# The low-rank normalizer: eight buffered z tiles, and Ln and Exp on ScalarE in place of reciprocals on VectorE

**Trace summary.** How to read it: one execution, slowest core, us unless ns; L and a number is a source line. 1 busy time by engine, 2 the same in 40 slices (tenths; PEclk the granted TensorE clock), 3 DMA queues, 4 the chain that set the end, 5 groups by cost and what they waited for, 6 DMA issues and landing times.

```text
span 2345.9 us, 32437 instructions; the slowest of 8 cores (2327.8 to 2345.9 us)
## 1 busy us (share of the span) xinstructions
PE 1430.5 (61%) x10320; PEld 810.3 (35%) x10400; DVE 1436.8 (61%) x2000; ACT 687.0 (29%) x960; POOL 119.2 (5%) x137
## 2 busy tenths in 40 slices
PE   0088786877868688686952354474636548364564
PEld 0034333343333333333421133161514417162351
DVE  0265684848758485785845838375573736647375
ACT  0043241422324142242412223141413315142241
POOL 0001010010100101010100000000000000000000
PEclk9999797888878799887965677686868769686786
DMA  8610412204032130412227040220403021040300
GB/s 150 114 59 23 135 46 81 99 11 143 28 97 84 37 135 10 135 46 66 79 62 172 10 125 20 94 51 0 145 0 126 19 90 55 0 136 10 117 20 36
DMA packets 75229, 168.08 MB, mean 72 GB/s; under 512 B 38080, under 2 KB 38208, under 8 KB 69952
## 3 DMA queue, kind: packets, MB, share of 16 engines
q1 hardware_dynamic: 59632, 100.98, 14.1%
q0 software_dynamic: 15440, 65.02, 10.2%
HBM read 113.55 MB, written 67.11 MB: 77 GB/s over the span
## 4 chain that ended last, share of the span: by engine, by line
PE 40%; DVE 25%; DMA 14%; issue 10%; ACT 7%; SPq 1%; DVEq 1%; POOL 0%; ACTq 0%; POOLq 0%
DVE s_zb L1012 9%; PE PS L539 5%; PE PS L596 5%; PE PS L567 5%; PE PS L465 5%; DVE s_cv L280 4%; PE PS L888 3%; DMA s_p<-p_sp 3%; PE PS L937 3%; PE PS L1045 2%; PE PS L892 2%; PE PS L940 2%; PE PS L1048 2%; PE PS L626 2%; DMA s_vr<-vt_sp 2%
## 5 line engine op out<-in xcount | busy, mean ns | idle before, releaser
L465 PE MATMUL PS<-s_xnfm,s_wq 128*128 128x512 bf16 x1504 | 359.7, 398 | 40.3 <-ACT s_qk L488 32.5
L280 DVE SCALAR_TENSOR_TENSOR s_cv<-s_vh,s_cw,s_cv 128x512 bf16<-128x512 bf16 x384 | 324.8, 846 | 42.7 <-DVE s_cv L280 2.8
L908 DVE RECIPROCAL s_rr<-PS 128x512 f32<-128x512 f32 x64 | 214.9, 3358 | 125.4 <-PE PS L892 125.2
L955 ACT ACTIVATE s_er<-PS,s_con 128x768 bf16<-128x768 f32 (+5 forms) x256 | 226.1, 886 | 162.6 <-PE PS L940 162.6
L937 PE MATMUL PS<-s_q,s_kr 128*128 128x128 bf16 x1288 | 185.2, 230 | 109.1 <-DMA s_q<-q_sp 90.6
L465 PEld LDWEIGHTS PS<-s_xnfm,s_wq 128*128 128x128 bf16 x1536 | 154.8, 102 | 243.7 <-issue 79.6
L1012 DVE RECIPROCAL s_zb<-s_zb 128x1024 f32<-128x1024 f32 x32 | 209.6, 6551 | 36.7 <-ACT s_zb L1007 36.7
L940 PE MATMUL PS<-s_id,s_mlog 128*128 128x128 bf16 x1288 | 185.8, 230 | 0.0
L937 PEld LDWEIGHTS PS<-s_q,s_kr 128*128 128x128 bf16 x1288 | 132.6, 103 | 115.5 <-issue 113.6
L1018 PE MATMUL PS<-s_fq,s_kvb 128*128 128x512 bf16 x32 | 18.5, 579 | 245.9 <-DVE s_h L1029 214.6
L888 PE MATMUL PS<-s_er,s_vr 128*128 128x128 bf16 x1288 | 118.1, 224 | 76.6 <-ACT s_er L955 44.1
(11 more groups left out here) (100 smaller groups left out, 1849.6 us busy)
## 6 DMA issues: line engine op xcount, KB each, us to landing
s_xa<-x SPq DMA_DIRECT2D x32, 512.0 KB, 4.8
s_xb<-x SPq DMA_DIRECT2D x32, 512.0 KB, 4.0
p_sp<-s_p POOLq DMA_DIRECT2D x32, 512.0 KB, 4.6
s_p<-p_sp SPq DMA_DIRECT2D x32, 512.0 KB, 8.7
y<-s_p SPq DMA_DIRECT2D x32, 512.0 KB, 3.8
q_sp<-s_qk POOLq DMA_DIRECT2D x8, 1024.0 KB, 4.2
k_sp<-s_qk POOLq DMA_DIRECT2D x8, 1024.0 KB, 4.2
vt_sp<-s_vt POOLq DMA_DIRECT2D x8, 1024.0 KB, 8.6
```

Source lines behind the costliest of these rows:

```text
L280: cinc(e.scalar_tensor_tensor(s1_cv[:, ch, :], src, s_cw[:, ch, j:j + 1], s1_cv[:, ch, :], ALU.mult, ALU.add))
L465: last = e.matmul(bank(bsel, 0, 512), s1_wq[:, kc, 128 * m:128 * (m + 1)], s1_xnfm[:, kc, 1:513], start=(kc == 0), stop=(kc == 7), skip_gr ...
L908: cinc(e.reciprocal(s2_rr[:, 512 * half:512 * half + 512], PS[:, 512 * (6 + half): 512 * (6 + half) + 512]))
L955: return e.activation(s2_er[:, eslot, 0:128 * n], src, AF.Exp, bias=s_con[:, 0:1], scale=s_con[:, 1:2])
```

**Old kernel.**

| | before |
|---|---|
| time, median of 2 runs | 2389.13 us (2347.28 and 2430.97) |
| the profiled execution's own time | 2347.6 us |
| span of its slowest core | 2345.9 us (cores 2327.8 to 2345.9) |
| TensorE matmul busy | 1430.5 us (61%) |
| VectorE busy | 1436.8 us (61%) |
| ScalarE busy | 687.0 us (29%) |
| chain that ended last | TensorE 40%, VectorE 25%, DMA 14%, issue 10%, ScalarE 7% |
| largest line in that chain | VectorE s_zb L1012, 9% |
| granted TensorE clock, mean | 0.803 to 0.814 of full speed |

**Computes.**

```python
fq = elu(qh) + 1.0
fk = elu(kh) + 1.0
kv = einsum('bhsd,bhse->bhde', fk, vh)
z = einsum('bhsd,bhd->bhs', fq, fk.sum(2))
low = einsum('bhsd,bhde->bhse', fq, kv) / (z[..., None] + 1e-06)
h = (tele + conv_h + low).transpose(0, 2, 1, 3).reshape(b, s, c)
return h @ Wo
```

**Patch.** The z buffer grows from two tiles of 512 columns to eight. All four pairs of z tiles are made and copied first; the 1e-6 moves from the copies to the next step. One Ln over 128x4096 (with 1e-6 as bias), then one Exp over the same with scale -1, both in place on ScalarE, give 1/(z + 1e-6) for all heads. The numerators are then made head by head, in alternating banks 4 and 5, each followed by its multiplication and addition on VectorE. A column of the constants holds the scale -1.

```diff
-    cvals = np.zeros((128, 4), np.float32)
+    cvals = np.zeros((128, 8), np.float32)
+    cvals[:, 4] = -1.0
...
-    s_con = ap_("s_con", [128, 4], F32)
+    s_con = ap_("s_con", [128, 8], F32)
...
-    s2_zb = a2("s2_zb", [128, 2, 512], F32)
+    s2_zb = a2("s2_zb", [128, 8, 512], F32)
...
         lown = {}
+        zev = {}
         for hp in range(4):
             h0, h1 = 2 * hp, 2 * hp + 1
 
@@ -994,42 +996,40 @@
                                 start=True, stop=True, skip_group_check=True)
             wts = [("dve", fq_done), ("pe", tele_done[att_i(4 * st + 3, 7)])]
             if hp >= 1:
-                wts.append(("act", zev1))
+                wts.append(("act", zev[hp - 1]))
             W("tensor", z_fn, waits=wts, inc="pe")
             zmm = pl.val["pe"]
 
-            zwts = [("pe", zmm)]
-            if hp >= 1:
-                zwts.append(("dve", lown[h1 - 2]))
-            W("scalar", (lambda: lambda e: e.activation(
-                s2_zb[:, 0, :], bank(0, 0, 512), AF.Identity, bias=s_con[:, 2:3]))(),
-                waits=zwts, inc="act")
-            W("scalar", (lambda: lambda e: e.activation(
-                s2_zb[:, 1, :], bank(1, 0, 512), AF.Identity, bias=s_con[:, 2:3]))(),
-                waits=list(zwts), inc="act")
-            zev1 = pl.val["act"]
-
-            W("vector", (lambda: lambda e: e.reciprocal(
-                s2_zb[:].rearrange("p s t -> p (s t)"), s2_zb[:].rearrange("p s t -> p (s t)")))(),
-                waits=[("act", zev1), ("dve", lown[h0 - 2] if hp >= 1 else 0)], inc="dve")
-            zrec = pl.val["dve"]
-
-            def lmm_fn(e, h0=h0, h1=h1):
-                e.matmul(bank(4, 0, 512), s2_kvb[:, h0, :], s2_fq[:, h0, :],
-                         start=True, stop=True, skip_group_check=True)
-                return e.matmul(bank(5, 0, 512), s2_kvb[:, h1, :], s2_fq[:, h1, :],
+            W("scalar", (lambda h0: lambda e: e.copy(s2_zb[:, h0, :], bank(0, 0, 512)))(h0),
+              waits=[("pe", zmm)], inc="act")
+            W("scalar", (lambda h1: lambda e: e.copy(s2_zb[:, h1, :], bank(1, 0, 512)))(h1),
+              waits=[("pe", zmm)], inc="act")
+            zev[hp] = pl.val["act"]
+
+        zbf = s2_zb[:].rearrange("p s t -> p (s t)")
+        W("scalar", lambda e: e.activation(zbf, zbf, AF.Ln, bias=s_con[:, 2:3]),
+          waits=[("act", zev[3])], inc="act")
+        lnv = pl.val["act"]
+        W("scalar", lambda e: e.activation(zbf, zbf, AF.Exp, scale=s_con[:, 4:5]),
+          waits=[("act", lnv)], inc="act")
+        zdone = pl.val["act"]
+
+        for hh in range(H):
+            zb_ = hh % 2
+
+            def lmm_fn(e, hh=hh, zb_=zb_):
+                return e.matmul(bank(4 + zb_, 0, 512), s2_kvb[:, hh, :], s2_fq[:, hh, :],
                                 start=True, stop=True, skip_group_check=True)
-            W("tensor", lmm_fn, waits=[("dve", lown[h1 - 2]) if hp >= 1 else ("dve", norm_done[4 * st + 3])], inc="pe")
+            W("tensor", lmm_fn, waits=[("dve", lown[hh - 2]) if hh >= 2 else ("dve", norm_done[4 * st + 3])], inc="pe")
             lmm = pl.val["pe"]
 
-            for hh, zb_ in ((h0, 0), (h1, 1)):
-                def lno_fn(e, hh=hh, zb_=zb_):
-                    cinc(e.tensor_tensor(s2_scr[:], bank(4 + zb_, 0, 512), s2_zb[:, zb_, :], ALU.mult))
-                    cwt(e)
-                    return e.tensor_tensor(s2_h[:, hh, :], s2_h[:, hh, :], s2_scr[:], ALU.add)
-                W("vector", lno_fn, waits=[("pe", lmm), ("dve", zrec), ("dve", cadd_done),
-                                           ("dve", lown.get(hh - 1, 0))], inc="dve")
-                lown[hh] = pl.val["dve"]
+            def lno_fn(e, hh=hh, zb_=zb_):
+                cinc(e.tensor_tensor(s2_scr[:], bank(4 + zb_, 0, 512), s2_zb[:, hh, :], ALU.mult))
+                cwt(e)
+                return e.tensor_tensor(s2_h[:, hh, :], s2_h[:, hh, :], s2_scr[:], ALU.add)
+            W("vector", lno_fn, waits=[("pe", lmm), ("act", zdone), ("dve", cadd_done),
+                                       ("dve", lown.get(hh - 1, 0))], inc="dve")
+            lown[hh] = pl.val["dve"]
         h_done[st] = lown[7]
```

**Outcome.** Faster: a run takes 7.5% less time than it did.

| | before | after |
|---|---|---|
| time, median of all runs | 2344.42 us (10 runs) | 2170.03 us (11 runs) |
| span of the profiled run's slowest core | 2345.9 us | 2172.9 us |
| VectorE busy | 1436.8 us | 1230.8 us |
| ScalarE busy | 687.0 us | 740.4 us |
| TensorE matmul busy | 1430.5 us | 1409.6 us |

The ratio of after to before is 0.9247, with a 95% interval of 0.9232 to 0.9261: about 177 us less (0.0753 of 2344 us), where 122 us had been forecast. Some executions were slower, with one die at a lower clock (the 2430.97 us before is one of them by its time), and the ratio leaves them out.

What follows compares the result with a forecast made beforehand. VectorE's reciprocals were taken to bound the eight low-rank stages; 17 to 19.5 us saved less 3 us given back, net 14 to 16.5 us a stage, took 122 us off 2347.6 us: 2226 us, range 2195 to 2262 us.

Steps and rivals of the forecast that it cites:

- main cause: In the eight low-rank stages, VectorE's 32 reciprocals, 6.55 us each, 209.6 us in all, set the end; TensorE and ScalarE wait.
- time given back in the output products: After each low-rank stage: first group of sixteen output matmuls, before mostly under the last reciprocal, overlaps only two heads; 3 us lost.
- rounds of z: In each low-rank stage: three more rounds of z matmuls and two 0.68 us copies, 3 us each, 9 us in all.
- table loads: In each low-rank stage: two loads of 1.28 us if Ln and Exp don't share a table; half weight on each case.
- Ln, Exp and hand-offs: In each low-rank stage: Ln and Exp over 128x4096, sized by an existing Exp's 3.62 us, 7.2 us; hand-offs a few tenths.
- eight heads: End of each low-rank stage: eight heads follow the normalizer at 1.33 us each, 10.6 us.
- strongest way to no gain: Table switches and second passes, about 6 us a stage, and output matmuls at lower clock, about 8 us; time about 2338 us.

**Why the prediction had the direction right and the size wrong.**

**The main cause was named.** The forecast was that the eight low-rank stages were bound by VectorE's 32 reciprocals, 6.55 us each, and that taking them off VectorE would shorten every stage. That holds. With the reciprocals alone replaced by Ln and Exp on ScalarE, pair by pair and with the old buffer, the kernel ran at 0.9202 of before, the changed kernel at 0.9247. With the new buffer and order but the reciprocals back on VectorE it ran at 0.9864. And with a 0.69 us multiplication in place of each reciprocal, all else as before, it ran at 0.9131: the eight stages, measured from the first z pair (the first two z tiles copied to SBUF) to the last head's addition, got 187.4 us shorter, just what the instructions got shorter (5.86 us, 32 times). So the 209.6 us of reciprocals had been on the path whole.

The last stage shows what went and what came. Its 46.9 us before were 4.7 us up to the first reciprocal, 26.2 us of four reciprocals, 4.6 us of three hand-offs to ScalarE and back, and 11.4 us of heads with the gaps ahead of them. Its 24.73 us after are 6.47 us of three more z rounds, 7.77 us of Ln and Exp with hand-offs, and 10.49 us of heads.

**The size was too small: 15.2 us a stage was forecast, 22.1 us was measured** (66.33 us from the first z pair to the last output cast in the last stage before, 44.22 us after; a cast is ScalarE's copy of a finished pair of output tiles out of PSUM). Eight times the difference is 55 us, the distance from the forecast 2226 us to 2170 us. The steps that failed are three terms of the forecast's sum, all priced too high: the time given back in the output products (24 of the 55 us over eight stages), the rounds of z (20 us) and the table loads (10 us). Term by term:

| term, us in one stage | forecast | last stage after |
|---|---|---|
| three more rounds of z products and copies | 9 | 6.5 |
| Ln, Exp and hand-offs (0.7 left for these in the sum) | 7.9 | 7.8 |
| table loads | 0 or 2.5, half weight each | 0 |
| eight heads | 10.6 | 10.5 |
| time given back in the output products | 3 | 0.05 |

- *The give-back of 3 us, the largest miss.* The forecast said that the first group of sixteen output products, which before ran under the last reciprocal, would now stand behind the heads. It does: the first cast starts 3.3 us after the last addition (2147.43 - 2144.14) instead of 1.2 us. But the forecast left out that the second group gets faster. The 5.99 us wait of a cast, from which it took its 3 us, was itself the wait for that slow second group. Before, TensorE ran most of the first group, then idled 4.5 us for the seventh head, and the second group began at the lower clock level: its products came 0.43 us apart (1.2 GHz), then 0.215 us (2.4 GHz). After, the first eight products of the first group are the slow ones, and no pause longer than 1.5 us follows; the second group runs at 0.215 us throughout and its cast waits 4.00 us. Two microseconds are lost and two regained. All eight stages show it: the first cast starts 3.1 to 4.3 us after the last addition instead of 1.25 us, and the second follows it after 5.0 to 5.1 us instead of 6.4 to 7.9 us. From last addition to last cast it is 19.43 us before and 19.48 us after in the last stage, and 157.8 us before and 158.6 us after over all eight. That the pause is what cost the clock is read from these rows; no run changed the pause alone.
- *The rounds of z at 3 us each.* The forecast put 3 us on a round, of which two copies of 0.68 us were the only part read from a row. They take 1.90, 2.25 and 2.32 us from copy to copy. The copies are shorter (0.59 us without the 1e-6 as an operand, 0.68 us with it), the second of a pair starts 0.48 us after the first, and the products of the first of these rounds still run at the upper clock level (0.22 us apart; 0.38 us in the last one).
- *The table loads.* The rows of before did not settle whether Ln and Exp need loads, so the forecast gave them half weight. After, there are 24 loads as before, so they cost nothing. The Trainium skill's page "ScalarE: Activation LUTs", section "Table sets: the hidden batching unit", names a shipped set that holds both exp and ln, so that the pair needs one load and not two. The trace agrees: between Ln and Exp lie 0.09 us and no load.
- *Ln and Exp at the price of the existing Exp.* They take 3.71 us each against 3.62 us: right. They are on the path: with one more ScalarE pass over the same tile, the heads began 3.69 us later.

**The strongest way to no gain did not occur.** It needed table switches, second passes and all output products at the lower clock. There were no switches and one pass each, and the granted clock in the output products rose from 0.83 to 0.97.

**The new buffer earned little here.** With the reciprocals on VectorE it ended the three hand-offs of 1.53 us in each stage, and the kernel took 1.4% less time (0.4% to 2.4%). With Ln and Exp pair by pair, the old one-pair buffer gives 43.9 us for the last stage up to its last cast, the change 44.2 us. The deep buffer saves 2.2 us before the last addition, and gives 2.4 us back because the output products then start later; over the eight stages it saves 17.3 us and gives back 22.4 us. Whether the whole kernel gains or loses a few tenths of a per cent by it stays open: 0.9247 lies inside the other run's interval, 0.9126 to 0.9278.

**The rest of the kernel did not contribute.** TensorE's mean granted clock rose from 0.806 to 0.835 on the slowest cores, but outside these stages nothing got faster by more than the cores differ. The first sweep ended 5.0 us earlier (first score product of the second sweep at 1236.9 us before, 1231.9 us after; the other cores lie between 1223 and 1236 us), and the second sweep outside these stages and their output products took about 6 us longer. The way from the seventh stage's last output addition to the eighth stage's first z pair, for example, is 68.0 us before and 69.5 us after. The mean rose because stretches at a low granted clock went: in the last stage 46.9 us at 0.56 became 24.7 us at 0.54.

**What to carry to other kernels.**

Ask of a costly instruction on the path what one column of it takes, against a plain operation of the same engine in the same trace, and then whether another engine, idle in that stage, can do it: here 6.55 us against 0.69 us on VectorE, and 2.3 us for Ln and Exp on ScalarE. Busy time alone does not say that it is worth doing: before the change, the 64 reciprocals of the attention kept VectorE busy for 214.9 us, about as long as the normalizer's 209.6 us, but the chain of waits that ended last holds only 44 us of them, and all of the normalizer's. What replacing those would bring was not tested. When work moves behind a wait, follow the granted clock of the next group too: here a group that started later ran its slow products itself, and the next one ran at the upper level, so that two microseconds lost in one wait came back in another. And change one thing at a time: the rearrangement that came with this change was not needed for its gain, since the kernel with Ln and Exp alone ran at 0.9202 of before.

**What the runs showed of the hardware.**

- VectorE's reciprocal in f32 takes 6.55 us for 1024 columns, 6.4 ns a column; a multiplication by a constant of the same tile took 0.69 us, a ninth of it. The smaller reciprocals from PSUM (3.36 us for 512 columns) cost nearly the same per column, 6.6 ns:

```profile
L908 DVE RECIPROCAL s_rr<-PS 128x512 f32<-128x512 f32 x64 | 214.9, 3358 | 125.4 <-PE PS L892 125.2
```

- ScalarE's Ln and Exp take the same time: 3.71 us for 4096 columns and 1.15 us for 1024, so (3707 - 1147) / 3072 = 0.833 ns a column and about 0.3 us fixed.
- The Trainium skill's page "ScalarE: Activation LUTs", section "What ACT_TABLE_LOAD costs", gives 0.833 ns a column for every function, and about 93 ns more for an operand given as a column of SBUF. Both agree with the runs: 0.833 ns a column as just worked out, and 0.68 to 0.69 us for the copy of 512 columns with the 1e-6 from SBUF, 0.59 us for the one without.
